# A second feed-forward that scatters its results to token order, with plain loads back and two groups of batches

### What is the reference?

```python
x = x + attn_a(layernorm(x))   # attention over chunks of 32 tokens
x = x + ffn(layernorm(x))      # mixture of 8 experts, 2 for each token
x = x + attn_b(layernorm(x))   # 16 heads of 8 numbers, over 512 tokens
x = x + ffn(layernorm(x))      # the same experts once more

# ffn, for each token:
probs = softmax(logits)                       # 8 experts
weights of the two largest, divided by their sum
act = gelu(x @ gate0[e].T) * (x @ gate1[e].T) # 256 hidden numbers
out = sum over the two experts of weight * act @ linear_w[e]
```

### What does the change do?

The results of the second feed-forward are no longer stored in block order and gathered by token. Each row that is scattered into `xs` is now 130 numbers long: 128 values, a row number, and the token's weight. The row number is the token's place in a new DRAM tensor `yt`, which has one half for the first expert of each token and one for the second. Both numbers are written by two POOL copies into the normalised rows, first for the first expert, then, once those four scatters have landed, for the second (`scatter_tagged`). When a quad is loaded, DVE copies the weights aside and takes the maximum of the row number and a dump row for the padding rows of a block (`ff_tags`, `block_pads`). `ff_rows` multiplies by the weight while it empties PSUM, into one of four buffers. POOL then scatters the quad's rows to `yt` by four indirect DMAs (`rows_back`). When a group's quads are done, SP loads the two halves of a batch back in token order with two plain DMAs of 256 KB (`tokens`), and DVE adds them (`added`, two operations of 128x512).

The second feed-forward has two groups in place of three: batches 0 to 5 (56 blocks) and 6 to 7 (24 blocks), so 20 quads and 40 steps. Tables are made at other places, and the routing of batch 7 sits at later steps. One fill of `xs` with zeros goes, since its third region goes; one constant load (`ids`) comes. The first feed-forward keeps its way, apart from one more operation in `block_counts`.

The diff, cut to its core:

```diff
-GROUPS = ((0, 0, 4), (0, 4, 4), (1, 0, 4), (1, 4, 3), (1, 7, 1))
+GROUPS = ((0, 0, 4), (0, 4, 4), (1, 0, 6), (1, 6, 2))
+TAGGED = P + 2
+YBUFS, YOFFS = 4, 8
-COMBINE_STEPS = (28, 32, 35, 39, 43)
+COMBINE_STEPS = (35, 36, 37, 38, 39, 40)
...
         @block.sync
+            sp.dma_start(ids[:, :], d["ids"]).then_inc(m["w_loaded"], 16)
...
-            fill(xs[BASE[4]:BASE[4] + NE * S].rearrange("(e p a) d -> p e (a d)", e=NE, p=P), "filled_rest")
...
+                if q - XSLOTS >= FF_QUADS[1][0]:
+                    sp.wait_ge(m["yto_ready"], q - XSLOTS + 1 - FF_QUADS[1][0])
...
+            def tokens(b):
+                k = group_of(1, b)
+                if first_of(1, b):
+                    for q in range(last_quad(k) + 1 - YBUFS, last_quad(k) + 1):
+                        sp.wait_ge(*stored_rows(q))
+                if b >= 6:
+                    sp.wait_ge(m["res_f"], B + b - 5)
+                else:
+                    sp.wait_ge(m["res_f"], B)
+                to = tokens_in[b % 6]
+                for c in range(2):
+                    sp.dma_start(to[:, c * T:(c + 1) * T, :], yt[c * TOKENS + b * S:c * TOKENS + (b + 1) * S].rearrange("(t p) e -> p t e", p=P)).then_inc(m[f"yin_{b}"], 16)
...
-                    if q >= q0 + 2:
+                    if f == 0 and q >= q0 + 2:
                         rows_out(q - 2)
...
-            for b in range(B):
-                result(b)
+            for k in range(FIRST_FF2, len(GROUPS)):
+                _, first, n = GROUPS[k]
+                for b in range(first, first + n):
+                    tokens(b)
+                for b in range(first, first + n):
+                    result(b)
...
         @block.vector
+            def added(b):
+                dve.wait_ge(m[f"yin_{b}"], 32)
+                for c in range(2):
+                    last = dve.tensor_tensor(batch(b), batch(b), tokens_in[b % 6][:, c * T:(c + 1) * T, :], ALU.add)
...
             def ff_rows(q):
...
+                    if n >= YBUFS:
+                        dve.wait_ge(*stored_rows(q - YBUFS))
+                    dve.wait_ge(m["yto_ready"], n + 1)
+                    dve.tensor_tensor(ybufs[ybuf_of(q)], bank[6][:, :].rearrange("p (t e) -> p t e", e=P),
+                                      ywt[:, n % YOFFS, :].unsqueeze(2).to_broadcast([P, T, P]), ALU.mult).then_inc(m["y_ready"], 1)
+            def ff_tags(q):
+                n = q - FF_QUADS[1][0]
+                dve.wait_ge(m["pads_ready"], ff_group(q)[0] - FIRST_FF2 + 1)
+                if n >= YOFFS:
+                    dve.wait_ge(*stored_rows(q - YOFFS))
+                dve.tensor_copy(ywt[:, n % YOFFS, :], xin[:, q % XSLOTS, :, P + 1])
+                dve.tensor_tensor(yto[:, n % YOFFS, :], dumped[:, 4 * n:4 * n + 4], xin[:, q % XSLOTS, :, P], ALU.max).then_inc(m["yto_ready"], 1)
...
                 if at == (15, 1) and last_of(1, b):
                     block_counts(group_of(1, b), bank[7])
-                    if b < B - 2:
-                        block_starts(group_of(1, b))
-                        block_places(group_of(1, b))
...
+                    if i == B - 1 and at == (10, 1):
+                        block_starts(FIRST_FF2)
+                    if i == B - 1 and at == (11, 0):
+                        block_pads(FIRST_FF2)
...
-                if s in (4, 8, 9, 11):
-                    for at in {4: ((6, 1), (7, 0)), 8: ((11, 0), (11, 1)), 9: ((12, 0), (12, 1)), 11: ((13, 1), (14, 0), (14, 1), (15, 0))}[s]:
+                if s in (4, 9, 10, 13, 14):
+                    for at in {4: ((6, 1), (7, 0)), 9: ((11, 0), (11, 1)), 10: ((12, 0), (12, 1)), 13: ((13, 1), (14, 0), (14, 1)), 14: ((15, 0),)}[s]:
                         finish_at(B - 1, at)
...
         @block.gpsimd
+            def scatter_tagged(b, c):
+                n = B + b
+                if c == 0:
+                    pool.wait_ge(m["slot_ready"], n + 1)
+                    pool.wait_ge(m["wtok_ready"], n + 1)
+                else:
+                    pool.wait_ge(*half_scattered(n))
+                pool.sem_inc(m["passed"], 1)
+                pool.tensor_copy(tagged_rows(n)[:, :, P], id_of[:, c, b, :])
+                pool.tensor_copy(tagged_rows(n)[:, :, P + 1], wtok[:, b * T:(b + 1) * T, c]).then_inc(m["tagged"], 1)
+                pool.wait_ge(m["tagged"], 2 * b + c + 1)
+                for t in range(T):
+                    col = (b * T + t) * 2 + c
+                    pool.indirect_dma_start(xtagged, bass.IndirectOffsetOnAxis(ap=slots[:, col:col + 1], axis=0), tagged_rows(n)[:, t, :],
+                                            None).then_inc(m[f"scat_{ROW_SLOT[n]}"], 16)
+            def rows_back(q):
+                n = q - FF_QUADS[1][0]
+                pool.wait_ge(m["yto_ready"], n + 1)
+                pool.wait_ge(m["y_ready"], q + 1)
+                for t in range(T):
+                    pool.indirect_dma_start(yt, bass.IndirectOffsetOnAxis(ap=yto[:, n % YOFFS, t:t + 1], axis=0), ybufs[ybuf_of(q)][:, t, :],
+                                            None).then_inc(m[f"back_{n % YBUFS}"], 16)
...
-            scatter(2 * B - 2)
-            finish_normalised(B - 1)
-            scatter(2 * B - 1)
-            for b in range(B):
-                gathered(1, b)
+            q0, q1, _ = ff_steps(1)
+            scatter_tagged(B - 2, 0)
+            scatter_tagged(B - 2, 1)
+            for q in range(q0, q1):
+                if q == q0 + 1:
+                    finish_normalised(B - 1)
+                if q in (q0 + 5, q0 + 6):
+                    scatter_tagged(B - 1, q - q0 - 5)
+                rows_back(q)
```

More of the change, by code:

```diff
@@ L257, in last_in_slot, with ybuf_of, last_quad, half_scattered @@
             return max([k for k in range(n) if ROW_SLOT[k] == ROW_SLOT[n]], default=None)
+        def ybuf_of(q):
+            first = FF_QUADS[1][0]
+            return q % 2 if q < first else (q - first) % YBUFS
         def stored_rows(q):
-            return (m["yout_0"], m["yout_1"])[q % 2], 16 * (q // 2 + 1)
+            n = q - FF_QUADS[1][0]
+            if n < 0:
+                return (m["yout_0"], m["yout_1"])[q % 2], 16 * (q // 2 + 1)
+            return m[f"back_{n % YBUFS}"], 16 * T * (n // YBUFS + 1)
+        def last_quad(k):
+            return QUAD0[k] + BLOCKS[k] // 4 - 1
+        def half_scattered(n):
+            name, count = scattered(n)
+            return name, count - 16 * T
         def over_tiles(ap2):
@@ L301, in _ @@
             load(7)
-            fill(xs[BASE[4]:BASE[4] + NE * S].rearrange("(e p a) d -> p e (a d)", e=NE, p=P), "filled_rest")
-            for end in (BASE[1], BASE[4], XROWS):
+            for end in (BASE[1], 2 * BASE[1], XROWS):
                 sp.dma_start(xs[end - DUMP:end].rearrange("(e p a) d -> p e (a d)", e=2, p=P),
@@ L514, in block_starts, with block_pads @@
                                          ALU.mult, ALU.add).then_inc(m["table_ready"], 1)
+            def block_pads(k):
+                nb = BLOCKS[k]
+                at = sum(BLOCKS[FIRST_FF2:k])
+                link(dve.tensor_tensor(jump[:, 0:nb + 1, :], past[:, 0:nb + 1, :], pad[:, :].unsqueeze(1).to_broadcast([P, nb + 1, NE]), ALU.mult))
+                link(dve.tensor_reduce(cum[:, 0:nb + 1], jump[:, 0:nb + 1, :], AX.X, ALU.add))
+                link(dve.scalar_tensor_tensor(padding[:, 0:nb], past[:, 0:nb, NE - 1], float(P), cum[:, 1:nb + 1], ALU.mult, ALU.add))
+                link(dve.tensor_tensor(padding[:, 0:nb], padding[:, 0:nb], cum[:, 0:nb], ALU.subtract))
+                dve.scalar_tensor_tensor(dumped[:, at:at + nb], padding[:, 0:nb], dump_from, dump_row[:, at:at + nb], ALU.is_ge, ALU.mult).then_inc(m["pads_ready"], 1)
             def block_places(k):
@@ L880, in _ @@
             feed_forward(1, heads_beside)
-            for b in range(5, B):
-                combine(1, b)
+            for b in range(len(COMBINE_STEPS), B):
+                added(b)
         @block.scalar
@@ L1196, in gathered @@
                 k = group_of(f, b)
-                last = QUAD0[k] + BLOCKS[k] // 4 - 1
+                last = last_quad(k)
                 if first_of(f, b):
@@ L1321, in heads_batch @@
                 if i >= 2:
-                    scatter(B + i - 2, 0, T)
+                    scatter_tagged(i - 2, 0)
                 if prepare:
@@ L1329, in heads_batch @@
                 if i >= 2:
-                    scatter(B + i - 2, T, 2 * T)
+                    scatter_tagged(i - 2, 1)
                 if finish:
@@ L1799 @@
 _INS = ("x", "wq", "wk", "wv", "wo", "wqb", "wkb", "wvb", "wfc", "cols", "rows", "rw", "pes", "wgate", "wdown",
-        "ident", "own", "iota", "kone", "count", "grid")
+        "ident", "own", "iota", "kone", "count", "ids", "grid")
 def kernel(L0_attn_a_x, L0_attn_a_Wq, L0_attn_a_bq, L0_attn_a_Wk, L0_attn_a_bk, L0_attn_a_Wv, L0_attn_a_bv, L0_attn_a_Wo,
@@ L1821 @@
     e8 = np.arange(NE)
```

(2 more changed lines are left out.)

129 lines of the change are left out of this document (79 added, 50 removed).

### What did one profiled run look like?

One profiled execution on the slowest core, in us unless ns is written; L12 is line 12 of the kernel. 1 busy time (PEld: TensorE's weight loads), 2 busy tenths in 40 slices (PEclk: granted clock), 3 DMA queues, 4 the chain that ended last, 5 costly groups with the idle time before them and its releaser, 6 DMA issues.

```text
span 989.8 us, 16494 instructions
## 1 busy us (share of the span) xinstructions
PE 879.9 (89%) x4850; PEld 581.5 (59%) x4850; DVE 707.6 (71%) x1808; ACT 585.5 (59%) x1263; POOL 475.6 (48%) x612
## 2 busy tenths in 40 slices
PE   4676858799998899999999999999999999999970
PEld 2344434688887555555555555555555547888860
DVE  3788888657464888788797888877878845555652
ACT  4776656555454277767767667666776775544420
POOL 1457878653256333336554665145352322216675
PEclk9777787799999699999999999989999999999995
DMA  8987002133349233343434524415263102334542
GB/s 298 400 326 291 25 25 63 46 97 107 102 113 297 76 118 133 99 141 110 157 119 126 167 77 152 127 59 167 88 189 99 62 4 62 92 100 131 138 137 78
DMA packets 92837, 128.62 MB, mean 130 GB/s; under 512 B 10768, under 2 KB 63376, under 8 KB 88336
## 3 DMA queue, kind: packets, MB, share of 16 engines
q1 hardware_dynamic: 74480, 68.22, 21.6%
q0 software_dynamic: 17408, 58.74, 18.7%
q10 hardware_dynamic: 864, 0.60, 0.2%
HBM read 71.94 MB, written 59.77 MB: 133 GB/s over the span
## 4 chain that ended last, share of the span: by engine, by line
PE 68%; DVE 15%; DMA 4%; POOL 4%; ACT 4%; issue 3%; SPq 1%; POOLq 0%; DVEq 0%; ACTq 0%
PE banks L1638 13%; PE banks L1670 12%; PE banks L1658 11%; PE banks L1591 6%; POOL ybuf L1207 4%; PE banks L1371 3%; PE banks L1565 3%; PE banks L1566 3%; PE banks L1567 3%; PE banks L1577 3%; DVE mpad_odd L755 3%; PE banks L1377 2%; DMA res<-in_x 2%; DMA ys<-yrow 2%; PE banks L1730 2%
## 5 line engine op out<-in xcount | busy, mean ns | idle before, releaser
L1043 ACT ACTIVATE wstage<-banks 128x512 f32<-128x512 f32 x512 | 275.5, 598 | 117.0 <-PE banks L1658 115.1
L1638 PE MATMUL banks<-room 128*128 128x512 f32 x512 | 231.2, 456 | 6.4 <-DVE mpad_odd L755 4.4
L1658 PE MATMUL banks<-qpm,room 128*128 128x512 f32 x512 | 202.6, 400 | 0.6 <-ACT wstage L1043 0.6
L755 DVE TENSOR_REDUCE mpad_even<-banks 128x1 fp32r<-128x512 f32 x256 | 163.3, 683 | 42.1 <-PE banks L1638 40.2
L755 DVE TENSOR_REDUCE mpad_odd<-banks 128x1 fp32r<-128x512 f32 x256 | 163.3, 682 | 28.3 <-PE banks L1638 26.8
L1207 POOL DMA_INDIRECT ybuf<-ys,yslots x128 | 122.1, 954 | 96.5 <-DMA ys<-yrow 55.1
L1638 PEld LDWEIGHTS banks<-room 128*128 128x128 f32 x512 | 98.5, 193 | 107.9 <-DVE mpad_odd L755 48.5
L1670 PE MATMUL banks<-wstage 128*32 128x512 f32 x1024 | 137.4, 609 | 0.0
L1190 POOL DMA_INDIRECT xs<-xn_ff,slots x96 | 94.6, 985 | 60.7 <-DVE slots L476 33.5
L722 DVE TENSOR_TENSOR prod<-banks,gel 128x512 f32<-128x512 f32 x84 | 57.8, 689 | 85.5 <-ACT gel L1012 85.0
L1012 ACT ACTIVATE gel<-banks 128x512 f32<-128x512 f32 x84 | 50.3, 599 | 98.7 <-PE banks L1567 98.6
(11 more groups left out here) (177 smaller groups left out, 1393.1 us busy)
## 6 DMA issues: line engine op xcount, KB each, us to landing
room<-kd POOLq DMA_DIRECT2D x32, 1024.0 KB, 5.2
xs<-yrow SPq DMA_DIRECT2D x9, 2048.0 KB, 14.6
xin<-xs SPq DMA_DIRECT2D x168, 64.0 KB
ys<-yrow SPq DMA_DIRECT2D x42, 256.0 KB, 2.3
room<-qd POOLq DMA_DIRECT2D x32, 256.0 KB, 4.7
qd<-qh SPq DMA_DIRECT2D x16, 256.0 KB, 2.9
kd<-kh SPq DMA_DIRECT2D x16, 256.0 KB, 3.3
res<-in_x SPq DMA_DIRECT2D x8, 256.0 KB, 5.9
```

Of the source, the lines that this page charges most:

```text
L755: dve.tensor_reduce(mpad[group % 2][:, at % T, hh, ONE:ONE + 1], scored[:, :], AX.X, ALU.max, negate=True).then_inc(m["sc_max"], 1)
L1043: act_e.activation(eb[:, n % EBUFS, h * S:(h + 1) * S], bank[KEY_BANKS[key % 3]][:, :], ACT.Exp, scale=SCALE_B).then_inc(m["st_exp"], 1)
L1638: pe.matmul(bank[SCORE_BANKS[n % 3]][:, :], qp[:, g, t * P:(t + 1) * P], kp[:, hh, g, :], start=True, stop=True).then_inc(m["sc_ps"], 1)
L1658: pe.matmul(bank[KEY_BANKS[n % 3]][:, :], kp[:, hh, g, t * P:(t + 1) * P], qpm[:, g % 2, :], start=True, stop=True).then_inc(m["st_ps"], 1)
```

### What were the times without the change?

| | before |
|---|---|
| median of 3 runs | 991.33 us (987.9 to 993.31) |
| profiled execution | 991.69 us |
| its span, first to last instruction | 989.8 us |
| mean granted TensorE clock | 0.932 |
| PE busy | 879.9 us (89%) |
| DVE busy | 707.6 us (71%) |
| ACT busy | 585.5 us (59%) |
| POOL busy | 475.6 us (48%) |

### What did the forecast say?

TensorE bounds the body, POOL's gathers the last 30 us. From the span of 989.8, 4.0 us before the second feed-forward and 19.7 behind give 966.1, plus 1.9 outside the span: 968, range 963 to 972, chance 0.58.

### Faster or slower?

Change in run time: -2.7%.

| | before | after |
|---|---|---|
| median | 991.39 us (987.9 to 993.31) | 963.25 us (962.79 to 967.17) |
| profiled execution, its span | 991.69, 989.8 us | 963.43, 961.5 us |
| PE, DVE, ACT, POOL busy | 879.9, 707.6, 585.5, 475.6 us | 864.9, 696.4, 579.7, 497.3 us |

The ratio is 0.973 (95% interval 0.969 to 0.977). Measured again beside its variants, the same kernel took 966.33 us and the kernel before 990.22, ratio 0.977 (0.975 to 0.980). The forecast was 968.

What follows compares the result with a forecast made beforehand.

Steps and rivals of the forecast that it cites:

- S: Stretch up to the first maximum of the heads; forecast at 325.0 us.
- A: Stretch from the heads' first maximum to the first product of the second feed-forward; forecast at 497.2 us.
- B: Stretch from the second feed-forward's first product to the end of POOL's last indirect DMA; forecast at 131.4 us.
- C: The tail, from the end of POOL's last indirect DMA to the end of the span; forecast at 12.5 us.
- The stall in the heads: Near 640 us, PE stands while VectorE makes a block table, then runs at half clock; 5.4 of 5.8 us saved.
- rival 3: In the heads, the stall only moves, to the counts of six batches, costing up to 5 us: 973; chance 0.11.
- Two more words for PE: At the second feed-forward's start, PE reads two more table words; +0.2 us, bounds 0 and 1.
- POOL's queue sets the end: Second feed-forward: from batch 7's weights at 870.2, POOL's scatters run without a gap until 957.6 us.
- Rival 2: End of the second feed-forward: POOL catches up and the results set the end, 3.5 us less, 964.5; chance 0.12.
- The loads of batches 0 to 5: Late second feed-forward: plain loads arrive before the adds at steps 35 to 40; no wait, bounds 0 and 5 us.
- rival 4: Scatters of 130-number rows are dear, so slower; +35 us, 1003, if a row counts as two; chance 0.05.
- rival 1: Late second feed-forward: VectorE's adds of batches 0 to 5 hold POOL's full queue, +8.3 us, 976; chance 0.12.

Runs made afterwards that it cites:

- b_table_moved: The kernel before with starts and places of its first group's table moved from the fifth to the eighth turn of the heads; 984.39 us, 0.994 of before.
- a_early_route: The changed kernel with batch 7's slots and weights at step 12 instead of 13 and 14; 962.43 us, 0.972 of before.
- a_best: The changed kernel with batch 7's routing earlier, adds of batches 0 to 5 behind the last block, and batch 7's loads issued by ScalarE; 964.37 us.
- a_again: The changed kernel once more, unaltered, measured beside three of its variants; 966.33 us, 0.977 of before.
- a_probe_adds: The changed kernel with 16 more two-input SBUF adds on VectorE at steps 18 to 33, results unread; 967.74 us, 0.979 of before.
- b_groups: The kernel before with the regrouping alone, batches 0 to 5 and 6 to 7, results still gathered by POOL; 1002.48 us, 1.013 of before.

### Why the prediction came out near

Put into the same stretches, it said S 325.0 (before and 0.8), A 497.2, B 131.4 (957.6 - 826.23) and C 12.5, which add up to the span of 966.1. The profile says 320.3, 497.7, 131.9 and 11.5. What was the kernel's doing was forecast within 1 us in each stretch; most of the difference of 4.6 is S, which varies by as much without any change. So 963.25, at the very edge of the forecast's 963 to 972, and 966.33 are the same kernel. That A came out within 0.5 is partly luck: 1.1 us too little for the words and 0.2 too little for the stall stand against 0.4 too much for POOL's copies. Step by step:

- **The stall in the heads**, -5.4: 5.57, shown by b_table_moved. That the counts fit under VectorE's lead (rival 3) held: 1.40 us, no hole.
- **Copies and waits on POOL in the heads**, +0.4: the profile shows nothing of it; A is 502.03 - 5.57 + 1.28 without it, 497.74, and 497.70 was measured. As A varies by 1.6 us among like kernels, 0.4 can't be excluded either.
- **Two more words for PE**, +0.2 with an upper bound of 1: this step failed. They cost 1.28 us, outside the bound, because I had no row for a word. There was one: the 2.12 us of issue at this place in the kernel before, with five words.
- **The start**, +0.5 and +0.3: can't be told in either direction.
- **POOL's queue sets the end**: held, with its price. Weights ready 43.8 us behind the first product (861.86 - 818.04; the forecast had 870.2 - 826.23 = 44.0), 88.1 us of queue instead of 87.4. Rival 2 (results set the end) begins when more than the 3 us are taken off POOL: a_early_route has no gap yet, and a_best, with the late adds besides, has the first, 0.48 instead of 0.30 us.
- **The loads of batches 0 to 5**, no wait: this step missed as well, at no cost. VectorE waited 0.81 us for the first batch and 1.41 us for the second (0.58 and 0.35 in a_again), and the evacuation behind the second came 7.61 us after the one before it instead of 5.89. POOL lagged too far behind the results for this to leave a gap. VectorE's timeline:

```profile
924.73 1.42 DVE L617 TENSOR_TENSOR res<-res,ybuf 128x512 f32<-128x512 f32 x2 [0.81 <-DMA ybuf<-yt]
...
928.90 1.42 DVE L617 TENSOR_TENSOR res<-res,ybuf 128x512 f32<-128x512 f32 x2 [1.41 <-DMA ybuf<-yt]
...
930.84 0.68 DVE L814 TENSOR_TENSOR yrow<-banks,ywt 128x512 f32<-128x512 f32 x1
```

- **Tagged scatters** (rival 4): 0.95 to 1.08 us in the second feed-forward, as the others. Eight bytes more in a row cost POOL nothing.
- **The adds hold POOL** (rival 1), +8.3: 0.8 to 1.3. The row of before on which I set it low was four combining operations of 0.28 us each, so that at most the rest of one stood in the gather's way. The Trainium skill, SBUF — State Buffer, section "SBUF: two separate sides", has a VectorE operation with two SBUF inputs and a GpSimd operation that reads SBUF shut each other out for the whole instruction, whichever starts first. a_probe_adds agrees, less 0.12 us, for the four scatters that it lengthened; it differs for a scatter already under way, which neither held up an add nor was held up.
- **The tail**, 12.5: 11.54, out of two sizes that were off in opposite directions. Four loads take 6.15 us from the last landing (957.38 - 951.23), where 5.3 were forecast. Behind the last add come 2.68 us, where I took over 4.44 from the end of the kernel before. What SP waited for at the end, before and then after (waited for: total, times, longest):

```profile
SPq L68 <- PEq L68: 1.9, 1, 1.9
SPq L68 <- DMA out<-res: 1.9, 1, 1.9
```

```profile
SPq L74 <- DMA out<-res: 1.9, 1, 1.9
SPq L74 <- PEq L74: 0.2, 1, 0.2
```

The store's wait is the same; 1.7 us of the 4.44 were a wait for TensorE's queue at the end of the program, and belonged to no store.

### What carries over to other kernels?

One half of a change may be worth less than nothing alone: the regrouping cost 12 us without the scatter. When a queue without gaps sets the end, look for its last wait and ask what feeds that; here two small pieces of routing moved by one and two steps brought 3 us. A small addition to an engine's preamble (words, registers) is priced from the idle time that the same kind of instruction already causes there, not guessed.

### What was not expected?

- Reading one more word of a table into TensorE's queue costs 0.64 us (3.40 against 2.12 us for seven and five) where the engine has nothing queued, and nothing visible among queued matmuls.
- A two-input add lengthens a scatter only if the scatter begins while the add runs, by the rest of the add less 0.12 us (0.15, 0.42 and 0.48 us with 0.28, 0.54 and 0.60 left); one that began 0.01 us into an add (902.05) escaped.
- The three kernels that end with gathers (before, b_table_moved, b_groups) wait 1.9 to 2.0 us for TensorE's queue at the very end, and the ten that end with plain loads 0.2. Why stays open; it was not tried.
- The time up to the heads varies by 4.6 us from profile to profile for one and the same program, more than most of the edits here are worth.
